# Half-array matmuls in the preparations of the second attention of a four-layer kernel

## The edit

The products of W_uv and W_o no longer add zero-padded pairs: each head's matmul loads 64 columns of weights and writes its own half of the output partitions. The latent of the first 512 tokens goes to partitions 0 to 63 and that of the second 512 to partitions 64 to 127 of one bank, copied out by one ScalarE instruction instead of two. The key matmuls then read the two halves of the partitions in turn, with the key weights stored twice. The first input shrinks by half (a spare tile keeps the later tiles in place), the tile of the latent is half as long.

```diff
--- before.py
+++ after.py
@@ -712,15 +712,16 @@
         self.ctxT = sb("ctxT", [P, KD, TOK])
         self.w_kvc, self.w_dq = sb("w_kvc", [P, KD, KVC]), sb("w_dq", [P, KD, P])
         self.uqT, self.ukT = sb("uqT", [P, H1, QC]), sb("ukT", [P, H1, KVC])
-        self.uvT2, self.wo = sb("uvT2", [P, H1, 2 * KVC]), sb("wo", [P, H1, D])
+        self.uvT, self.wo = sb("uvT", [P, H1, KVC]), sb("wo", [P, H1, D])
+        sb("margin", [P, H1, KVC])
         self.qr = sb("qr", [QC, H1, RD])
-        self.key_w = sb("key_w", [KVC, FW])
+        self.key_w = sb("key_w", [2 * KVC, FW])
         self.key_cos, self.key_sin = sb("key_cos", [P, 2, RD]), sb("key_sin", [P, 2, RD])
         self.seg_i, self.key_id = sb("seg_i", [P, NT], I32), sb("key_id", [P, S])
         self.s_seg, self.s_in = sem("seg_loaded"), sem("inputs_loaded")
         self.seg_loads = [(self.seg_i, "seg"), (self.key_id, "key_id")]
         self.loads = [(self.w_kvc, "w_kvc"), (self.key_w, "key_w"), (self.key_cos, "la_cos"), (self.key_sin, "la_sin"),
-                      (self.qr, "qr"), (self.w_dq, "w_dq"), (self.uqT, "uqT"), (self.ukT, "ukT"), (self.uvT2, "uvT2"),
+                      (self.qr, "qr"), (self.w_dq, "w_dq"), (self.uqT, "uqT"), (self.ukT, "ukT"), (self.uvT, "uvT"),
                       (self.wo, "la_wo")]
         self.n_in = 16 * len(self.loads)
 
@@ -746,7 +747,7 @@
         env = self.e
         sb = lambda n, s, d=F32: env.sb(f"la_{n}", s, d, mem)
         sem = lambda n: env.sem(f"la_{n}")
-        self.kvcT = sb("kvcT", [KVC, TOK])
+        self.kvcT = sb("kvcT", [P, TOK // 2])
         self.turn_a, self.turn_b = sb("turn_a", [P, NT, RD]), sb("turn_b", [P, NT, RD])
         self.seg, self.seg_low = sb("seg", [P, NT]), sb("seg_low", [P, NT])
         self.s_bias = sem("bias_step")
@@ -777,19 +778,21 @@
 
     def tensor_latent(self, pe):
         pe.wait_ge(self.s_in, self.n_in)
-        for c in range(2):
-            for k in range(KD):
-                last = pe.matmul(self.bank(c)[0:KVC, :], self.w_kvc[:, k, :], self.ctxT[:, k, c * 512:(c + 1) * 512],
-                                 start=k == 0, stop=k == KD - 1)
-            last.then_inc(self.s_kvT, 1)
+        for k in range(KD):
+            for c in range(2):
+                last = pe.matmul(self.bank(0)[c * KVC:(c + 1) * KVC, :], self.w_kvc[:, k, :],
+                                 self.ctxT[:, k, c * 512:(c + 1) * 512], start=k == 0, stop=k == KD - 1)
+        last.then_inc(self.s_kvT, 1)
 
     def tensor_keys(self, pe):
-        pe.wait_ge(self.s_kvTc, 2)
-        for t in range(NT):
-            last = pe.matmul(self.bank(2 + t // 4)[:, (t % 4) * FW:(t % 4 + 1) * FW], self.kvcT[:, tokens(t)], self.key_w[:],
-                             start=True, stop=True)
-            if t % 4 == 3:
-                last.then_inc(self.s_key, 1)
+        pe.wait_ge(self.s_kvTc, 1)
+        for q in range(NT // 2):
+            for c in range(2):
+                rows = slice(c * KVC, (c + 1) * KVC)
+                last = pe.matmul(self.bank(2 + c)[:, q * FW:(q + 1) * FW], self.kvcT[rows, tokens(q)], self.key_w[rows, :],
+                                 start=True, stop=True)
+                if q == NT // 2 - 1:
+                    last.then_inc(self.s_key, 1)
 
     def tensor_products(self, pe):
         for n in range(self.PRODUCTS):
@@ -806,8 +809,8 @@
                 for j in range(2):
                     for i in range(2):
                         h = 2 * (2 * n - 8 + j) + i
-                        last = pe.matmul(self.bank(n)[:, j * D:(j + 1) * D], self.uvT2[:, h, :], self.wo[:, h, :],
-                                         start=i == 0, stop=i == 1)
+                        last = pe.matmul(self.bank(n)[i * KVC:(i + 1) * KVC, j * D:(j + 1) * D], self.uvT[:, h, :],
+                                         self.wo[:, h, :], start=True, stop=True)
             last.then_inc(self.s_p, 1)
         pe.wait_ge(self.s_ph, self.PRODUCTS)
 
@@ -818,9 +821,8 @@
         act.activation(self.wa_hi[:, :, KVC:], self.qr[:], ACT.Copy).then_inc(self.s_qrh, 1)
 
     def scalar_latent(self, act):
-        for c in range(2):
-            act.wait_ge(self.s_kvT, c + 1)
-            act.activation(self.kvcT[:, c * 512:(c + 1) * 512], self.bank(c)[0:KVC, :], ACT.Copy).then_inc(self.s_kvTc, 1)
+        act.wait_ge(self.s_kvT, 1)
+        act.activation(self.kvcT[:], self.bank(0)[:], ACT.Copy).then_inc(self.s_kvTc, 1)
 
     def scalar_keys(self, act):
         for n in range(2):
@@ -2329,12 +2331,10 @@
     d["w_dq"][:, :, :QC] = kmaj(i["L1_xattn_W_dq"])
     d["uqT"] = c(i["L1_xattn_W_uq"].reshape(QC, H1, HD1).transpose(2, 1, 0))
     d["ukT"] = c(i["L1_xattn_W_uk"].reshape(KVC, H1, HD1).transpose(2, 1, 0))
-    uvT = i["L1_xattn_W_uv"].reshape(KVC, H1, HD1).transpose(2, 1, 0)
-    d["uvT2"] = np.zeros((P, H1, 2 * KVC), np.float32)
-    d["uvT2"][:, 0::2, :KVC], d["uvT2"][:, 1::2, KVC:] = uvT[:, 0::2], uvT[:, 1::2]
+    d["uvT"] = c(i["L1_xattn_W_uv"].reshape(KVC, H1, HD1).transpose(2, 1, 0))
     d["la_wo"] = c(i["L1_xattn_W_o"].reshape(H1, HD1, D).transpose(1, 0, 2))
     d["qr"] = c(i["L1_xattn_W_qr"].reshape(QC, H1, RD))
-    d["key_w"] = c(np.concatenate([np.eye(KVC, dtype=np.float32), i["L1_xattn_W_kr"]], axis=1))
+    d["key_w"] = c(np.tile(np.concatenate([np.eye(KVC, dtype=np.float32), i["L1_xattn_W_kr"]], axis=1), (2, 1)))
     d["la_cos"], d["la_sin"] = rotary(RD)
     d["seg"] = c(i["itok_BxS_0_1023"].reshape(NT, P).T)
     d["key_id"] = c(rows(np.arange(S, dtype=np.float32)))
```

## The program it belongs to

```python
kv_c = kv @ W_kvc                                   # 1024 x 64, the latent
q_c = q @ W_dq
q_nope = (q_c @ W_uq).reshape(b, lq, H, HD)         # H = 16, HD = 128
k_nope = (kv_c @ W_uk).reshape(b, lk, H, HD)
v = (kv_c @ W_uv).reshape(b, lk, H, HD)             # W_uv: 64 x (16*128)
k_rope = _rope(kv_c @ W_kr, lk)
scores = (q_nope . k_nope + q_rope . k_rope) * scale
out = (softmax(scores) . v).reshape(b, lq, H * HD)
return out @ W_o                                    # W_o: (16*128) x 256
```

## Baseline

| what | value |
|---|---|
| median of three runs | 1391.66 us (1387.46 to 1392.12) |
| the profiled execution | 1389.62 us, span 1387.8 us |
| mean granted TensorE clock | 0.958 of 2.4 GHz |
| PE busy | 1244.5 us, 90% of the span |
| PE weight loads busy | 1062.4 us, 77% |
| DVE busy | 963.0 us, 69% |
| ACT busy | 754.6 us, 54% |
| POOL busy | 467.0 us, 34% |

### Profiler output for the unedited kernel

One profiled execution on the slowest core, in us unless ns is written; L12 is line 12 of the kernel. 1 busy time (PEld: TensorE's weight loads), 2 busy tenths in 40 slices (PEclk: granted clock), 3 DMA queues, 4 the chain that ended last, 5 costly groups with the idle time before them and its releaser, 6 DMA issues. The chain is left out here.

```text
span 1387.8 us, 22075 instructions
## 1 busy us (share of the span) xinstructions
PE 1244.5 (90%) x7804; PEld 1062.4 (77%) x7806; DVE 963.0 (69%) x2636; ACT 754.6 (54%) x1956; POOL 467.0 (34%) x599
## 2 busy tenths in 40 slices
PE   2699956899969999979998999999899599999998
PEld 1566634788857887769988988889898488888887
DVE  7599978344556777777887878888786644454544
ACT  1477724333328888757665676566665433333332
POOL 2211224222215545544354364353532122222221
PEclk8799977899989999999999999999999799999999
DMA  7000001122101100000010010000000233332221
GB/s 293 1 1 1 1 1 51 43 76 77 65 35 44 39 2 1 1 31 1 1 39 31 1 39 17 16 1 2 1 1 1 71 118 117 115 108 107 107 106 58
DMA packets 18941, 63.26 MB, mean 46 GB/s; under 512 B 2888, under 2 KB 4488, under 8 KB 17168
## 3 DMA queue, kind: packets, MB, share of 16 engines
q1 hardware_dynamic: 18832, 61.85, 12.5%
HBM read 60.63 MB, written 1.21 MB: 45 GB/s over the span
## 5 line engine op out<-in xcount | busy, mean ns | idle before, releaser
L1023 POOL TENSOR_TENSOR f_w_lo<-f_stage,f_w_hi 128x768 fp32r<-128x768 f32 x49 | 90.7, 1853 | 319.2 <-ACT f_w_hi L1049 319.2
L1503 POOL TENSOR_TENSOR ga_prob<-ga_prob,ga_rinv 128x128 f32<-128x128 f32 (+1 forms) x256 | 120.2, 506 | 178.1 <-DVE ga_rinv L1647 178.1
L1183 DVE TENSOR_TENSOR f_silu_weighted<-bank,f_wb 128x512 f32<-128x512 f32 x96 | 66.4, 692 | 136.2 <-ACT bank L1079 130.4
L84 PE MATMUL bank<-f_h_hi,f_w_hi 128*128 128x512 f32 x392 | 155.5, 397 | 0.0
L86 PE MATMUL bank<-f_h_hi,f_w_lo 128*128 128x512 f32 x392 | 155.5, 397 | 0.0
L85 PE MATMUL bank<-f_h_lo,f_w_hi 128*128 128x512 f32 x392 | 154.6, 394 | 0.0
L1087 ACT ACTIVATE f_act_hi<-bank 128x512 fp32r<-128x512 f32 x98 | 58.6, 598 | 162.2 <-DVE bank L1187 162.2
L1189 DVE TENSOR_TENSOR f_act_lo<-bank,f_act_hi 128x512 fp32r<-128x512 f32 x98 | 67.8, 691 | 72.3 <-ACT f_act_hi L1087 72.3
L1568 ACT ACTIVATE ga_prob<-ga_prob,ga_nmax 128x128 f32<-128x128 f32 (+1 forms) x256 | 112.6, 446 | 1.5 <-DVE ga_nmax L91 1.5
L84 PE MATMUL bank<-f_w_hi,f_act_hi 128*128 128x256 f32 x392 | 110.9, 283 | 2.7 <-DVE f_act_lo L1189 2.7
L86 PE MATMUL bank<-f_w_hi,f_act_lo 128*128 128x256 f32 x392 | 111.3, 284 | 0.0
(11 more groups left out here) (339 smaller groups left out, 3924.2 us busy)
## 6 DMA issues: line engine op xcount, KB each, us to landing
f_wb<-f_w_rows SPq DMA_DIRECT2D x40, 512.0 KB, 4.0
f_stage<-in_f_weights SPq DMA_DIRECT2D x49, 384.0 KB, 3.0
ga_stage_w<-in_ga_w SPq DMA_DIRECT2D x4, 1280.0 KB, 5.7
ga_stage_wo<-in_ga_wo SPq DMA_DIRECT2D x4, 1024.0 KB, 4.7
la_wo<-in_la_wo SPq DMA_DIRECT2D x1, 2048.0 KB, 15.8
x<-in_x SPq DMA_DIRECT2D x1, 1024.0 KB, 5.1
la_ctxT<-in_ctxT SPq DMA_DIRECT2D x1, 1024.0 KB, 6.9
qa_mask<-in_mask SPq DMA_DIRECT2D x1, 1024.0 KB, 10.6
```

Of the source, the lines that this page charges most:

```text
L84: pe.matmul(out, ah, bh, start=start, stop=False, skip_group_check=True)
L1023: pool.tensor_tensor(w_lo[j][:], stage[j][:], w_hi[j][:].bitcast(F32), ALU.subtract).then_inc(s_lo, 1)
L1183: dve.tensor_tensor(sgw[:], GATE[c][:], wb[r % NWB][:, c * CH:(c + 1) * CH], ALU.mult).then_inc(s_sgw, 1)
L1503: pool.tensor_tensor(prob[:, h, cols], prob[:, h, cols], rinv[:, h, t:t + 1].broadcast_to([P, cols.stop - cols.start]), ALU.mult).then_inc ...
```

## Timing with the edit

The edit hardly moved the run time (-0.16%).

| | before | after |
|---|---|---|
| median | 1390.45 us (20 runs) | 1388.05 us (20 runs) |
| lowest, highest | 1387.46, 1392.28 us | 1387.06, 1389.71 us |
| span of the profiled execution | 1387.8 us | 1386.1 us |

The ratio is 0.9984 with a 95% interval of 0.9978 to 0.9991: about 2.2 us less, 1.3 to 3.1 us (the two medians differ by 2.4 us). The kernel before has a slightly lower median here than in its first three runs (1391.66 us), as it was timed again beside the new one.

The account below looks back on a forecast made before the run. The change acts on some 17 us of TensorE work opening the first experts, with the weight products on the path. Products 2.4, bias 0.5 and normalisation 0.3 sum to 3.2 us (0.23%): 1388.5 us, from 1384.5 to 1391.8.

Parts of the forecast that it names:

- neighbouring halves overlap: Weight products of W_uv and W_o: matmuls alternating between column halves overlap, expected to take half the time.
- the products would bring 2.4 us: Products of W_uv and W_o, on the path: last high part at about 259.2 instead of 261.6, 2.4 us less.
- The first step: First weight product, made at half clock: would come after about 1.6 us instead of 3.1.
- The second: Products after the first: about 1.3 us each, at the pace of ScalarE and GpSimd, instead of 1.72.
- ScalarE and GpSimd would set the pace from there: After the first weight product: these engines set the pace, about 1.3 us for a product (GpSimd 1.26).
- the keys lie off the path: Key matmuls: 2 instead of 3.78 us, but the routing waits for VectorE's bias, which ends later than the logits.
- earlier GpSimd work would save 0.8 us on VectorE: VectorE's bias and normalisation: GpSimd's rotation and splits shift earlier, for 0.5 us and 0.3 us less.
- The bias was to gain 0.5 us: Last bias step on VectorE, 1.65 us: earlier keys move GpSimd's rotation off it, possibly onto earlier steps; 0.5 us less.
- The normalisation was to gain 0.3 us: VectorE's normalisation, held up by GpSimd's splits: the single latent copy starts them 0.5 us earlier; 0.3 us less.
- The feared way to a slower kernel: Halves do not overlap in the products and earlier GpSimd work costs VectorE 2 us: about 1393.5 us; slower given 0.05.

## Review

### Why the prediction was right, and one term of it wrong

The main cause of the 2.2 us (ratio 0.9984): two matmuls that write different halves of the output partitions run at once on TensorE, so the products of W_uv and W_o, which stand on the path, take 4.75 us instead of 8.30. With these products alone on halves the kernel was faster by as much (0.9986); with all but these products changed it was not faster (1.0009); and with both heads of a pair sent to the same half, which leaves the other half of the output unwritten, the same count of 64-column matmuls took 8.41 us and the gain was gone (1.0005).

**That neighbouring halves overlap: right.** It was read from another place of the same trace, where alternating half matmuls of the same 256 columns took 1.95 us for 16 records. At full clock the products did the same: their last 20 weight loads took 2.11 us, near 0.11 us each, against 0.21 us with both heads in one half. The Trainium skill states it too ("TensorEngine Tiling (Array Packing)", section Tiling Modes): different tiles of the array can load weights and multiply in parallel. The trace agrees, with two weight loads at a time and a pair every 0.43 us at half clock.

**That the products would bring 2.4 us: right in size, 2.33 us, but partly by luck** (15.86 to 13.53 us from the first weight product to the first down matmul). The steps given for it, a first product 1.5 us sooner and then three at 1.3 us instead of 1.72, add up to 2.8 us and not to 2.4. The first step was too large: that product came out of TensorE 2.03 us after its start (253.87 - 251.84) and not 1.6, as all of it ran at half clock (granted 0.50 up to 254 us), while the one before the change had its end at a rising clock (0.74 from 254 to 255 us) and took 3.16 us. So it gave 1.13 us. The second was good: the path from the first exact copy to the last high part shrank from 5.67 us (255.30 to 260.97) to 4.32 (253.87 to 258.19), 1.35 us where the steps give 1.26. Another 0.14 us was lost as the four products started that much later after the first weight product (5.31 us against 5.17).

**That ScalarE and GpSimd would set the pace from there: right.** TensorE gained 3.55 us in these matmuls and the path 2.33; the rest became idle time of TensorE, which waits 2.70 us for the last high part instead of 1.58. With four tiles for exact copies instead of two, so that ScalarE no longer waited for GpSimd, the way from the first weight product to the experts' first down matmul became another 0.8 us shorter (12.70 us, in one profiled execution). The Trainium skill says of the copying out of PSUM ("TensorEngine Tiling (Array Packing)", section Performance Considerations) that tiling speeds up TensorE but not that. The trace agrees: even with four tiles TensorE idled 1.88 us for ScalarE's last high part.

**That the keys lie off the path: right.** They end earlier by 1.7 us on the clock of this stage, and the transposes of the logits come 2.5 us sooner (232.33 - 207.30 = 25.03 us after the latent's first matmul, then 229.39 - 206.90 = 22.49), yet VectorE scales the logits at 26.92 and 26.88 us after it: it is busy with the bias until then (the first two lines are of the kernel before, the others of the one after).

```profile
232.33 0.69 PE L1218 MATMUL bank<-ident,f_logitT 32*128 32x32 f32 x8 [0.68 <-ACT f_logitT L1061]
...
234.22 0.28 DVE L1124 TENSOR_SCALAR f_score<-bank,f_total 128x64 f32<-128x64 f32 x1
```

```profile
229.39 0.68 PE L1220 MATMUL bank<-ident,f_logitT 32*128 32x32 f32 x8 [0.68 <-ACT f_logitT L1063]
...
233.78 0.28 DVE L1126 TENSOR_SCALAR f_score<-bank,f_total 128x64 f32<-128x64 f32 x1
```

**That earlier GpSimd work would save 0.8 us on VectorE: wrong, it saved about 0.05 us.** This is the term that was mis-sized. It had two parts. The bias was to gain 0.5 us, since the rotation of the keys on GpSimd moves off the bias's last step. That step did fall from 1.65 to 0.69 us; but now the rotation begins on the first step, which takes 2.87 instead of 2.19 us, and goes on through the middle one, 5.26 instead of 5.03. The sum is 8.82 us against 8.87. The four kernels with the new keys gave 8.81 or 8.82 us, and the two with the old ones 8.87 and 9.02, so the earlier keys were worth 0.05 to 0.2 us. In the second of these two the last step took 0.70 us with the old keys as well, and the middle one 6.13. The normalisation was to gain 0.3 us from GpSimd's splits (its subtractions for the low parts) starting 0.5 us sooner. Those behind the latent's copy started 0.3 to 0.4 us sooner on the clock of this stage, but the normalisation took 8.08 us before and after, as they all fall on it both times:

```profile
217.74 2.38 POOL L861 TENSOR_TENSOR la_wa_lo<-la_qr,la_wa_hi 96x1024 fp32r<-96x1024 f32 x1
217.85 2.42 DVE L158 TENSOR_SCALAR f_xn<-x,f_moments,f_rstd 128x256 f32<-128x256 f32 x1
```

```profile
L158 DVE TENSOR_SCALAR f_xn<-x,f_moments,f_rstd x8: 401/606/2423, 212.5 to 220.2; 128x256 f32<-128x256 f32 x8
L158 DVE TENSOR_SCALAR la_xn<-x,la_moments,la_rstd x8: 404/406/411, 401.1 to 403.4; 128x256 f32<-128x256 f32 x8
```

All are of the kernel before: the timelines of GpSimd and VectorE, and the instructions of two normalisations (durations least, median, longest in ns). A tile of 0.40 us takes up to 2.42 us while GpSimd runs an instruction of 2.38 us. The second normalisation has the same eight tiles later in the program, with GpSimd idle: none of them takes over 0.41 us, and all take 2.67 us together. So the collision costs some 5.4 us here, early or late, as long as all the splits meet the normalisation. The Trainium skill has the lock behind it ("SBUF — State Buffer", section SBUF: two separate sides): for VectorE instructions of certain kinds, the port pair that VectorE shares with GpSimd is held for a whole instruction, and the other engine waits. The trace agrees with that, 2.42 against 0.40 us for a tile.

**In sum.** 3.2 us were forecast; the opening of the experts, from the latent's first matmul to the first down matmul, became 2.37 us shorter (55.53 to 53.16), and the timed ratio gives 2.2 us (1.3 to 3.1). That the predicted 1388.5 us was so close to the measured 1388.05 is partly luck: 0.8 us of the forecast did not come, and the kernel before was 1.2 us faster when it was timed at length than in the three runs that the prediction started from (1390.45 against 1391.66). The feared way to a slower kernel, no overlap and a collision on VectorE that costs 2 us, did not come about: the collision only moved.

### What to carry to other kernels

Where an output has 64 rows or fewer, send neighbouring matmuls to different halves of the output partitions instead of padding with zeros, and alternate: the same small matmuls in one half gain nothing. Then look at who empties PSUM, as here a third of TensorE's gain turned into waiting for it. Moving GpSimd instructions along a chain of VectorE work that they slow was worth some 0.05 us here; they would have to leave the chain. What that would bring is not shown, but the 5.4 us of the normalisation are an upper estimate for its part.

### What the runs showed of the hardware

TensorE finished the latent 2.1 us sooner (3.30 instead of 5.02 us, and a start 0.40 us earlier), and then had little to do. From 213 to 214 us its granted clock was 0.55, and 0.50 from there on (1.2 GHz); before the change it was 1.00 in the same microsecond (2.4 GHz) and fell only at about 217 us. The two rows, of before and of after, have the columns us, busy time (instructions) of PE, PEld, DVE, ACT and POOL, granted clock, DMA share, GB/s:

```profile
213.00:214.00 1.00, 0.29 (x3) 0.30 (x4) 1.00 (x4) 1.00 (x3) 0.18 (x1) 1.00 0.00 0
```

```profile
213.00:214.00 1.00, 0.69 (x3) 0.69 (x4) 1.00 (x3) 1.00 (x2) 0.64 (x1) 0.55 0.00 0
```

Here it cost nothing, since the transposes at half clock were waited for by nobody on the path. The fall goes with the new latent: counted from the latent's first matmul, all four kernels with it fell to 1.2 GHz in the seventh microsecond, and both with the old one in the tenth. No run here shows such a fall on the path.

Stretches that no kernel changed differ between profiled executions by as much as the whole effect: the latent's first matmul came between 206.90 and 208.68 us, and from the first down matmul to the end it took between 1124.46 and 1127.07 us in the six kernels.
